# Triangular solve inside an attention kernel: where the reciprocals of the row sums are applied

### What is the reference?

```python
logits = jnp.einsum('bhqd,bhkd->bhqk', q, k) * scale
probs = jax.nn.softmax(logits + causal_mask, axis=-1)
L = jnp.eye(s, dtype=probs.dtype) - jnp.tril(probs, -1)
rhs = jnp.diagonal(probs, axis1=-2, axis2=-1)[..., None] * v
A = jax.scipy.linalg.solve_triangular(L, rhs, lower=True)
attn_output = A.transpose(0, 2, 1, 3).reshape(b, s, HID)
return attn_output @ Wd.T + bd
```

### What does the change do?

The system is multiplied by D: (D - E) A = e v + (sum over earlier rows, unscaled). The inverse that is made is that of D - E. It is built by the same 31 pairs of instructions on the same scaled `xb`, only its diagonal starts at 1/D in place of 1. The right sides are then taken unscaled.

- POOL no longer sets the diagonal of `zb` to one early; it copies `rdb` to it once `rdb_ready` has come, in front of the scaling of `xb`. The third operation of `right_side` is gone.
- `next_rows` adds `pacc` and `rn` directly, in two halves, and its third operation is gone. The two halves no longer wait for each other; each signals `rr_ready`.
- `begin_inverse` loses the signal `rd_ready` and the wait for `rn_ready`, and gets a wait for `zb_ready` of the step before.
- TensorE waits for twice as many signals `rr_ready`.

```diff
@@ clear_inverse, scaled, right_side (POOL)
                 lk(nc.gpsimd.memset(zb[:, :, :], 0.0))
-                nc.gpsimd.memset(zb[:, :, :].rearrange("p k i -> p (k i)")[:, 0:NB * NB:NB + 1], 1.0).then_inc(s["zb_ready"], 1)
...
                 g.wait_ge(s["rdb_ready"], ss + 1)
+                nc.gpsimd.tensor_copy(zb[:, :, :].rearrange("p k i -> p (k i)")[:, 0:NB * NB:NB + 1], rdb[:, :]).then_inc(s["zb_ready"], 1)
                 g.wait_ge(s[x_ld[par]], 16 * 2 * NC * (ss // 2 + 1))
...
-                lk(nc.gpsimd.tensor_tensor(to, to, rsb[:, par, :, :, 0:HD], ALU.add))
-                g.wait_ge(s["rd_ready"], ss + 1)
-                nc.gpsimd.tensor_tensor(to, to, rdn[:, par, :].rearrange("p (b h) -> p b h", b=2).unsqueeze(3).broadcast_to([P, 2, H, HD]), ALU.mult).then_inc(s["rn_ready"], 1)
+                nc.gpsimd.tensor_tensor(to, to, rsb[:, par, :, :, 0:HD], ALU.add).then_inc(s["rn_ready"], 1)
@@ multiply_inverse (TensorE)
-                    wait_alone(pe, "rr_ready", 3 * ss + c, "passed_pe")
+                    wait_alone(pe, "rr_ready", 2 * (3 * ss + c), "passed_pe")
@@ begin_inverse (VectorE)
-                if ss >= 2:
-                    v.wait_ge(s["rn_ready"], ss - 1)
                 if ss:
                     v.wait_ge(s["xb_ready"], ss)
+                    v.wait_ge(s["zb_ready"], ss)
                 lk(V.reciprocal(rdn[:, par, :].rearrange("p (b h) -> p b h", b=2), rsb[:, par, :, :, HD]))
-                v.sem_inc(s["rd_ready"], 1)
@@ next_rows (VectorE)
-                    lk(V.tensor_tensor(parity(rr[rows, :, :, :], e), parity(pacc[tile_of(c, e), :, :, :], e),
-                                       rdn[rows, par, :].rearrange("p (b g e) -> p b g e", b=2, e=2)[:, :, :, e].unsqueeze(3).broadcast_to([NB, 2, G2, HD]), ALU.mult))
-                V.tensor_tensor(rr[rows, :, :, :], rr[rows, :, :, :], rn[rows, par, :, :, :], ALU.add).then_inc(s["rr_ready"], 1)
+                    V.tensor_tensor(parity(rr[rows, :, :, :], e), parity(pacc[tile_of(c, e), :, :, :], e), parity(rn[rows, par, :, :, :], e), ALU.add).then_inc(s["rr_ready"], 1)
```

More of the change, by code:

```diff
@@ L111, in adaln_block @@
             "r_done", "rT_sb", "rn_ps", "r_evac",
-            "rd_ready", "rdb_ready", "xb_ready", "zb_ready", "pool_link", "rn_ready", "z_ready", "px_done", "acur", "acc_done", "rr_ready",
+            "rdb_ready", "xb_ready", "zb_ready", "pool_link", "rn_ready", "z_ready", "px_done", "acur", "acc_done", "rr_ready",
             "xa_ld", "xr_ld", "tab_ld",
```

### What does the profiler show before the change?

How to read it: one execution, slowest core, us unless ns; L and a number is a source line. 1 busy time by engine, 2 the same in 40 slices (tenths; PEclk the granted TensorE clock), 3 DMA queues, 4 the chain that set the end, 5 groups by cost and what they waited for, 6 DMA issues and landing times.

```text
span 2176.2 us, 49870 instructions
## 1 busy us (share of the span) xinstructions
PE 1554.8 (71%) x21856; PEld 1057.2 (49%) x21856; DVE 1641.2 (75%) x3738; ACT 546.9 (25%) x787; POOL 163.8 (8%) x137
## 2 busy tenths in 40 slices
PE   5852566667867777778778788577696876869676
PEld 4432344334535445445445356346464554646456
DVE  5963777887686786776776854688888989888886
ACT  2001122221322332323333444121212212122220
POOL 1001111110011001100110101000000000000000
PEclk9765555655555655655655766678797978879787
DMA  4587222230220220120202203100000000000000
GB/s 142 116 171 131 57 57 57 57 57 9 58 49 29 38 55 24 38 50 9 50 28 31 48 4 99 30 1 1 6 6 1 6 1 6 2 6 6 1 6 6
DMA packets 130498, 84.30 MB, mean 39 GB/s; under 512 B 100711, under 2 KB 118249, under 8 KB 125801
## 3 DMA queue, kind: packets, MB, share of 16 engines
q1 hardware_dynamic: 130280, 81.11, 16.8%
HBM read 31.54 MB, written 49.28 MB: 37 GB/s over the span
## 4 chain that ended last, share of the span: by engine, by line
DVE 45%; PE 32%; issue 12%; SPq 4%; POOL 2%; DMA 2%; ACT 1%; ACTq 0%; DVEq 0%; POOLq 0%
DVE mraw L1231 10%; DVE zb L1279 7%; DVE tb L1274 7%; PE pb L1000 5%; PE pb L1025 4%; PE pb L1014 3%; DVE r L1416 3%; PE pb L895 3%; PE pb L846 2%; PE pb L915 2%; DVE iv L1343 2%; DVE hoty L1412 2%; PE pb L925 2%; POOL cst L552 2%; PE pb L992 2%
## 5 line engine op out<-in xcount | busy, mean ns | idle before, releaser
L1231 DVE TENSOR_REDUCE mraw<-pb 128x2 f32<-128x1024 f32 (+3 forms) x304 | 354.4, 1166 | 155.7 <-PE pb L851 111.8
L846 PE MATMUL pb<-kall,qa 48*128 48x512 bf16 (+3 forms) x768 | 164.3, 466 | 231.0 <-DVE mraw L1231 198.1
L631 ACT ACTIVATE et<-pb 128x1024 f32<-128x1024 f32 x224 | 228.3, 1023 | 309.5 <-PE pb L862 308.0
L1274 DVE TENSOR_TENSOR tb<-cst,zb 128x31 f32<-128x31 f32 (+15 forms) x496 | 195.3, 394 | 73.9 <-POOL cst L552 61.3
L1279 DVE TENSOR_TENSOR zb<-zb,tb 128x31 f32<-128x31 f32 (+15 forms) x496 | 195.7, 395 | 13.5
L895 PE MATMUL pb<-et,a_all 128*9 128x128 f32 x3584 | 201.8, 364 | 2.5 <-ACT et L631 1.9
L846 PEld LDWEIGHTS pb<-kall,qa 48*128 48x128 bf16 x768 | 37.9, 109 | 293.1 <-DVE mraw L1231 249.1
L1014 PE MATMUL pb<-r,hoty 128*128 128x64 bf16 x3072 | 123.2, 207 | 65.9 <-DVE r L1416 54.0
L862 PE MATMUL pb<-qm,kall 50*128 50x128 bf16 x2304 | 157.3, 279 | 0.7 <-ACT ed L631 0.7
L1014 PEld LDWEIGHTS pb<-r,hoty 128*128 128x128 bf16 x3072 | 117.9, 107 | 76.8 <-DVE r L1416 56.9
L1025 PE MATMUL pb<-up_s,su 128*128 128x128 f32 x1024 | 134.0, 288 | 0.0
(11 more groups left out here) (187 smaller groups left out, 2259.1 us busy)
## 6 DMA issues: line engine op xcount, KB each, us to landing
ed_d<-ed SPq DMA_DIRECT2D x32, 1024.0 KB, 4.5
cst<-ed_d SPq DMA_DIRECT2D x128, 64.0 KB, 5.1
qs_d<-qkp SPq DMA_DIRECT2D x48, 128.0 KB, 2.4
ks_d<-qkp SPq DMA_DIRECT2D x48, 128.0 KB, 2.4
qa<-qs_d SPq DMA_DIRECT2D x64, 96.0 KB, 2.6
kall<-ks_d SPq DMA_DIRECT2D x8, 672.0 KB, 22.4
xin<-L_attn_hidden_states SPq DMA_DIRECT2D x4, 512.0 KB, 8.0
out<-xs SPq DMA_DIRECT2D x8, 256.0 KB, 2.2
```

The costliest lines, as they stand in the source:

```text
L631: nc.scalar.activation(dst, src, ACT.Exp, scale=SCALE).then_inc(s["exp_done"], 1)
L846: last = mm(place, qa[64 * hh:64 * hh + KR, par, bb, g0 + m, :], kall[64 * hh:64 * hh + KR, batch(s_, bb), g0 + m, c0:c0 + w], start=True, ...
L1231: V.reduce_max(mraw[:, bb, :, g0:g0 + count, c0 // 512], pb[0][:, :].rearrange("p (e n) -> p e n", e=2)[:, :, 0:count * w].rearrange("p e ...
L1274: V.tensor_tensor(tb[:, 0:u, 0:w], xb[:, par, j:j + 1, u:].broadcast_to([P, u, w]), zb[:, 0:u, j:j + 1].broadcast_to([P, u, w]), ALU.mult) ...
```

### How long did it take before?

| | |
|---|---|
| timed runs | 2174.32 to 2178.51 us, median 2177.54 us |
| the profiled execution | 2178.26 us, its span 2176.2 us |
| VectorE busy | 1641.2 us (75% of the span) |
| TensorE matmul busy | 1554.8 us (71%) |
| POOL busy | 163.8 us (8%) |
| the 16 steps of the solve | about 165 to 1430 us |
| the expert half | about 1430 to 2176 us |

### Faster or slower?

Faster: a run takes 0.59% less time than it did.

Over 20 runs each, the changed kernel has a median of 2163.65 us (2144.58 to 2177.07) and the kernel before 2175.24 us (2166.27 to 2185.48). The ratio is 0.9941 with a 95% interval of 0.9922 to 0.9960: 0.6% faster, by 9 to 17 us. One run of the changed kernel, the slowest at 2177.07 us, counts as a slow one and is left out of the ratio. The forecast was 2165.0 us, 12.5 us less than the median of the three runs that were known then. A second comparison on one chip gave 0.9962 (0.9943 to 0.9982), so the gain holds, and one such comparison is good to about 4 us.

A forecast was written before the change was run, and what follows sets the result against it. VectorE (75% busy) and TensorE (71%) were taken to wait for each other, neither full. The terms -10.8 + 0.6 - 2.3 = -12.5 us took 2178.26 us to 2165.8 us, forecast as a 2165.0 us median, range 2155 to 2175 us.

The forecast's parts named there:

- One, `next_rows`: On VectorE in the solve: 0.45 us less in each of 48 calls, 24 of them counted, 10.8 us gained.
- the 0.53 us end of my range: In `next_rows`: if the two halves overlap, 0.53 us a call saved in place of 0.45, 12.7 us in all.
- Two, the start of an inverse: VectorE waiting for POOL: 0.12 us less before the transpose, 0.17 us more for the copy; +0.6 us over 12 steps.
- Three, POOL's last operation: VectorE's 128x60 addition no longer held up by POOL's L564: 0.45 us in five of six steps, 2.3 us gained.
- The sum: All three terms over the solve: -10.8 + 0.6 - 2.3 = -12.5 us, giving a forecast median of 2165.0 us.

The follow-up runs named there:

- the yardstick: The changed kernel unaltered, timed again beside other experiments on the same chip: 2163.62 us, ratio 0.9962 to the kernel before.

### Why was the prediction right?

**One, `next_rows`.** The step that carries the forecast held: 0.45 us a call goes, and about half of the 48 calls pass it on. I counted 24. One instruction put back cost 13 us, or 29 calls, three cost 38 to 43 us, or 28 to 32, with 7 to 8 us of uncertainty. So 24 is at the low end of what the runs show, and whether it is 24 or 30 they do not tell. The wait for the right side fell by 7.4 us; 15 x 0.45 + 2 x 0.17 = 7.1 us was what my count said.

The two halves, which no longer wait for each other, take 0.61 us together at 502.57 (0.60 to 0.62 in all 48 calls), and took 0.62 us with the wait. There is no overlap, and the 0.53 us end of my range is out. They read strips of PSUM that start 64 partitions apart (`tile_of` in the kernel). The Trainium skill states in "VectorE: DVE Perf Modes", section "Two Vector instructions with no wait between them", that an instruction whose input starts in another group of 32 partitions than the last one read from that memory starts only once all earlier ones have finished; the trace agrees with 0.61 us.

**Two, the start of an inverse.** I had +0.05 us a step: 0.12 less at the transpose, 0.17 more for the copy. The transpose gained 0.11. The wait grew by 0.21 us (2.62 to 2.83 at this place), over 14 steps by 40.0 - 36.7 = 3.3 us, with one step (440.09) at 3.17 us, because POOL answered 0.35 us later there, in both profiles of the changed kernel and in five of the seven others with the copy on POOL; why was not settled. The net is 3.3 - 14 x 0.11 = +1.8 us in place of +0.6. The copy takes 0.24 us, not 0.17, but the scaling starts 0.17 us after it, and POOL's first answer comes 0.05 us later than it did. That the step came out near is in part luck: I had taken 0.17 us as the copy's duration. As a term it was small enough for this not to matter.

**Three, POOL's last operation.** The mechanism, the 0.45 us and the six steps are right, as the kernel with that operation put back shows; that five of them count, 2.3 us, is below what its time can tell (4.6 us slower, good to some 7). A little of it came back elsewhere: in two steps the first addition takes 0.73 us in place of 0.19 and the product behind it 0.22 in place of 0.60. Over the first two pairs of all inverses VectorE has 38.3 us of work for 40.5 before (38.6 in the second profile), 1.9 to 2.2 us less and not 6 x 0.45 = 2.7.

**The sum.** -10.8 + 1.8 - 2.3 = -11.3 us with what was measured for the second term; the ratio says -9 to -17. The first term, which makes the sum, is known to no better than 7 us, so that the forecast lies within 2 us of the median is more than its parts can vouch for. It also started from a median of 2177.54 us in three runs, where 20 runs give 2175.24.

**What was off.** I said that TensorE's wait for the right side would fall from 1.27 us on average to about 0.8. It fell to 14.2 / 12 = 1.18 us, since five waits vanished from the count; the total was right. I took the three runs of before, 4.2 us apart, for the spread of this kernel; 20 runs spread over 19 us. And the two profiled executions differ by 2178.26 - 2159.93 = 18.3 us, more than the medians. 3.8 us of that arose before the first inverse, whose first product started at 205.2 us in one and 201.4 in the other, behind a transfer. From there to the last half of `next_rows` (1424.3 and 1405.7 us) it is 14.8 us, more than the forecast; what lies behind is as long in both to 1 us. The next section shows two of these steps.

**What stays open.** TensorE's granted clock, as the mean of a run, was 0.689 over the 20 runs of the changed kernel and 0.687 over the 12 of the yardstick, against 0.685 over the 29 runs of the kernel before that were timed beside the yardstick. Among the runs of one and the same kernel, a mean clock higher by 0.01 went with a time about 11 us shorter. By that, as an estimate, 2 to 4 us of the gain go with the clock. Whether the change raises the clock or chance did was not tried, and the forecast had no term for it.

### What carries over to other kernels?

An instruction on an engine that is 75% busy is worth its time in the share of its places where somebody waits for what stands behind it. That share is found by going through the calls in the timeline and asking who waits next; here half by count, and instructions put back without use agreed with it (22 to 38 of 48). Where an engine asks another for something and then stands still until it comes, ask earlier or use the answer later: moving the request, with no instruction changed, brought 17 us here, good to some 9, on top of the 9 to 17 us of the arithmetic that was saved.

### What I had not expected of the hardware

TensorE's granted clock differs between executions at the same place of the program, and steps of the solve differ with it. Two neighbouring steps, before and then after (the stretches lie between the starts of the inverses; the third figure from the end is the mean granted clock):

```profile
382.60:446.44 63.84, 44.15 (x900) 29.87 (x900) 49.90 (x102) 16.39 (x25) 9.57 (x9) 0.61 0.23 49
446.44:514.02 67.58, 46.38 (x838) 30.34 (x835) 52.03 (x100) 16.39 (x25) 9.91 (x9) 0.58 0.24 46
```

```profile
373.93:440.09 66.16, 49.36 (x902) 31.84 (x902) 48.63 (x100) 16.49 (x25) 8.97 (x8) 0.53 0.21 48
440.09:500.88 60.79, 39.62 (x834) 25.98 (x832) 50.28 (x98) 16.41 (x25) 9.29 (x8) 0.67 0.27 51
```

The first step is 2.3 us longer after the change, at a mean granted clock of 0.53 for 0.61; the second is 6.8 us shorter, at 0.67 for 0.58. In the second of them the small matmuls (64 in the trace) that multiply the first right side of a step took

```profile
494.38 1.88 PE L915 MATMUL pb<-rn,vt 32*32 32x8 f32 x64
```

in the kernel before, at a granted clock of 0.50, which is the lower level of 1.2 GHz, and

```profile
486.11 1.18 PE L913 MATMUL pb<-rn,vt 32*32 32x8 f32 x64
```

after it, at a granted clock of 1.00, the upper level of 2.4 GHz. Directly ahead of each, TensorE was at work without idle time. The change is not needed for this: in the step behind, the same matmuls of the changed kernel took

```profile
553.00 1.18 PE L913 MATMUL pb<-rn,vt 32*32 32x8 f32 x64
```

in its first profile, at 1.00, and

```profile
555.24 1.88 PE L913 MATMUL pb<-rn,vt 32*32 32x8 f32 x64
```

in its second, at 0.50. A single pair of profiles therefore says little about a step: the sum over all steps, many runs and the waits that no clock makes (2.62 us in 14 steps, to 0.01 us) carry the argument.
